# Layer 1 and conv1 as 64x64 tiles on crossed pairs of row chunks

### What is the reference?

```python
def _gn(v, G=32, eps=1e-5):
    B_, C_, H_, W_ = v.shape
    g = v.reshape(B_, G, C_ // G, H_, W_)
    m = jnp.mean(g, axis=(2, 3, 4), keepdims=True)
    s = jnp.var(g, axis=(2, 3, 4), keepdims=True)
    return ((g - m) / jnp.sqrt(s + eps)).reshape(v.shape)

x = x + _L0_conv_ref(_gn(x), ...)   # channel c shifted by its own (dh, dw), then a 64 x 64 matrix over channels, and a bias
x = x + _L1_conv_ref(_gn(x), K)     # one 3 x 3 kernel, the same for every channel
x = x + _L2_conv_ref(_gn(x), ...)   # below
x = x + _L3_conv_ref(_gn(x), ...)   # rfft2, high-pass mask, product with the spectrum of a 3 x 3 convolution 64 -> 64, irfft2, bias

def _L2_conv_ref(x, w1, b1, g1, be1, m1, v1, a_prelu, w2, b2, g2, be2, m2, v2):
    edge = _haar_edge(x)                                     # (3a - b - c - d) / 2 of each 2 x 2 block
    edge = jax.image.resize(edge, x.shape, method='bilinear')
    h = _bn(_conv3x3(x, w1, b1), g1, be1, m1, v1)            # conv1
    h = jnp.where(h > 0, h, a_prelu[0] * h)
    h = _bn(_conv3x3(h, w2, b2), g2, be2, m2, v2)            # conv2
    return x + h + edge
```

### Which lines change?

Layer 1 and conv1 are issued as 64 x 64 tiles. Chunk k is computed together with chunk k+7: the rows of chunks 7 to 13 are held with their two parities exchanged between the partition halves, so that the quarters that have 9 products in one chunk have 18 in the other. `crossed` issues the pair in two halves, in each of which a row half of the array feeds one bank at a time, with a wait on the first accumulation before the other row half adds to the same bank. conv1 reads across the border of the exchanged rows with a second, rolled weight matrix (`P1t`) and shorter matmuls. The steps of the spectrum are dealt out anew (4 with layer 1, 4 between, 11 with conv1), the splits and statistics likewise; the edge groups come after conv1 as one block, the small one of two rows first; conv3's chunk q goes beside conv2's chunk q. The leaky slope is one activation and a maximum in place of two activations and a sum.

```diff
-FFT_AT = 8
-FFT_L1 = K1 - FFT_AT
+MID = K0 // 2
+CROSSED = K0 // 2
+TWISTED = R * MID
+ORDER = [k + MID * lower for k in range(MID) for lower in range(2)] + [K1 - 1]
+PLACE = {k: n for n, k in enumerate(ORDER)}
+FFT_L1 = 4
 FFT_GAP = 4
-FFT_C1 = STEPS - FFT_L1 - FFT_GAP
-PAIRS = K1 + 2
+FFT_C1 = [1, 1, 2, 2, 2, 2, 1]
+PAIRS = K1 + 1
 L0_AT = 2
-HEAD = 6
+HEAD = 3
-GN0_AT = 7
+SPLIT3_WITH = 5
+SPLIT0_L1 = 4
+SPLIT0_C1 = 5
 GN1_AT = 9
-EDGE_AT = 5
+EDGE_VALUES = [0.375, 1.125, -0.125, -0.375]
...
+def twisted(s):
+
+    return int(TWISTED <= s < HALF)
+
+
+def runs(s0, n):
+
+    cuts = sorted({s0, s0 + n} | {c for c in (TWISTED, HALF) if s0 < c < s0 + n})
+    return [(a, b - a, twisted(a)) for a, b in zip(cuts, cuts[1:])]
...
+def split3_with(p):
+
+    return range(SPLIT3_WITH * p, min(SPLIT3_WITH * p + SPLIT3_WITH, K1))
+
+
+def split0_l1(p):
+
+    return range(SPLIT0_L1) if p == CROSSED - 1 else ()
+
+
+def split0_c1(j):
+
+    first = SPLIT0_L1 + SPLIT0_C1 * j
+    return range(first, min(first + SPLIT0_C1, K0))
+
+
+def steps_c1(j):
+
+    first = FFT_L1 + FFT_GAP + sum(FFT_C1[:j])
+    return range(first, first + FFT_C1[j])
...
+C1_TILES = {(0, 0): tile_products((0,)), (1, 0): tile_products((0, 1)), (0, 1): tile_products((0, 1)), (1, 1): tile_products((1,))}
...
-            def layer1(i, k, back):
+            def crossed(half, step, done, first, second, between=None):
+
+                ahead = [[len(first[rg][column]) for rg in range(2)] for column in range(2)]
+                one, two = max(ahead[0]), max(ahead[1])
+
+                def issue(terms, column, t, opens, closes, signal):
+                    for rg in range(2):
+                        column_terms = terms[rg][column]
+                        if t < len(column_terms):
+                            acc, lhs, rhs = column_terms[t]
+                            last = t == len(column_terms) - 1
+                            mm = nc.tensor.matmul(acc, lhs, rhs, start=opens and t == 0, stop=closes and last)
+                            if last:
+                                mm.then_inc(signal, 1)
+
+                for t in range(one):
+                    issue(first, 0, t, True, False, half[0])
+                    issue(first, 1, t, True, False, half[1])
+                issue(first, 1, one, True, False, half[1])
+                if between:
+                    between()
+                eng.wait_ge(half[0], step)
+                eng.sem_inc(tiled, 1)
+                for t in range(one + 1, two):
+                    issue(first, 1, t, True, False, half[1])
+                    issue(second, 0, t - one - 1, False, True, done)
+                issue(second, 0, two - one - 1, False, True, done)
+                eng.wait_ge(half[1], step)
+                eng.sem_inc(tiled, 1)
+                rest = max(len(second[rg][column]) for rg in range(2) for column in range(2))
+                for t in range(rest):
+                    issue(second, 1, t, False, True, done)
+                    issue(second, 0, two - one + t, False, True, done)
+
+            def layer1_terms(k, bank_of, rg):
+
+                s0, n = chunk(k)
+                columns = []
+                for column in range(2):
+                    to = column ^ twisted(s0)
+                    acc = bass.AP(bank_of, column * C * 512, [[512, C], [W, n], [1, W]])
+                    terms = []
+                    for dx, which, wp, rp in C2_TILES[rg, to]:
+                        m = (dx * 2 + which) * 128 + to * C
+                        rhs = at(A, ASIZE, [[ROW, n], [1, W]], FRONT + (s0 + which) * ROW + rp * PITCH + dx - 1, rg * C, C)
+                        terms.append((acc, PKw[rg * C:(rg + 1) * C, wp, m:m + C], rhs))
+                    columns.append(terms)
+                return columns
+
+            def layer1(i, p, back):
                 b = i - 1
-                s0, n = chunk(k)
-                if k == 0:
+                if p == 0:
                     eng.wait_ge(fl[1], due(i, 1, 1))
                     eng.wait_ge(pads, due(i, 3, 3))
                     if back:
                         eng.wait_ge(c2_ev, due(i - 1, K1, K1))
-                eng.wait_ge(lo[1], due(i, TC[1], min(k + 1, K0)))
-                if k >= CB:
-                    eng.wait_ge(l1_ev, due(i, K1, k - CB + 1))
-                terms = conv_terms(PKw, lambda which, dx, part: win(A, s0 - 1 + which, n, part, dx - 1))
-                for t, (lhs, rhs) in enumerate(terms):
-                    if back and k == 0 and t == len(terms) // 2:
-                        average(3, b, 0)
-                    mm = nc.tensor.matmul(bank(PS[k % CB], n * W), lhs, rhs, start=t == 0, stop=t == len(terms) - 1)
-                mm.then_inc(l1_mm, 1)
-
-            def conv1(i, k):
-                s0 = R * k
-                if k == 0:
-                    eng.wait_ge(fl[2], due(i, 1, 1))
+                eng.wait_ge(lo[1], due(i, TC[1], min(p + MID + 1, K0)))
+                if p >= 2:
+                    eng.wait_ge(l1_ev, due(i, K1, 2 * p - 2))
+                if p == CROSSED:
+                    products(bank(L1B[2 * p % 4], W),
+                             conv_terms(PKw, lambda which, dx, part: win(A, HALF - 1 + which, 1, part, dx - 1))).then_inc(l1_mm, 1)
+                    return
+                eng.sem_inc(tiled, 1)
+                upper = [layer1_terms(p, L1B[2 * p % 4], rg) for rg in range(2)]
+                lower = [layer1_terms(p + MID, L1B[(2 * p + 1) % 4], rg) for rg in range(2)]
+                crossed(l1_half, due(i, 2 * CROSSED, 2 * p + 2), l1_mm, [upper[0], lower[1]], [lower[0], upper[1]],
+                        (lambda: average(3, b, 0)) if back and p == 0 else None)
+
+            def conv1_terms(k, bank_of, rg):
+
+                s0, columns = R * k, []
+                for to in range(2):
+                    terms = []
+                    for which in range(2):
+                        for r0, n, twist in runs(s0 + which, R):
+                            pi = rg ^ twist
+                            acc = bass.AP(bank_of, to * C * 512 + (r0 - which - s0) * W, [[512, C], [W, n], [1, W]])
+                            for dx, tap, wp, rp in C1_TILES[pi, to]:
+                                if tap == which:
+                                    m = (dx * 2 + which) * 128 + to * C
+                                    rhs = at(A, ASIZE, [[ROW, n], [1, W]], FRONT + (r0 + 1) * ROW + rp * PITCH + dx - 1, rg * C, C)
+                                    terms.append((acc, (P1t if twist else P1w)[rg * C:(rg + 1) * C, wp, m:m + C], rhs))
+                    columns.append(terms)
+                return columns
+
+            def conv1(i, j):
+                if j == 0:
+                    eng.wait_ge(fl[2], due(i, FOLDS[2], 2))
                     eng.wait_ge(t2_zero, due(i, 2, 1))
-                if k == K0 - 1:
+                if j == CROSSED - 1:
                     eng.wait_ge(t2_zero, due(i, 2, 2))
-                eng.wait_ge(lo[2], due(i, TC[2], min(k + 2, K1)))
-                if k >= CB:
-                    eng.wait_ge(c1_act, due(i, 2 * K0, 2 * (k - CB + 1)))
-                products(bank(PS[k % CB]), conv_terms(P1w, lambda which, dx, part: win(A, s0 + which, R, part, dx - 1)))\
-                    .then_inc(c1_mm, 1)
+                eng.wait_ge(lo[2], due(i, TC[2], min(2 * j + 4, K1)))
+                if j >= 1:
+                    eng.wait_ge(c1_act, due(i, K0, 2 * j - 1))
+                eng.sem_inc(tiled, 1)
+                upper = [conv1_terms(j, PS[2 * j % CB], rg) for rg in range(2)]
+                lower = [conv1_terms(j + MID, PS[(2 * j + 1) % CB], rg) for rg in range(2)]
+                crossed(c1_half, due(i, 2 * CROSSED, 2 * j + 2), c1_mm, [upper[0], lower[1]], [lower[0], upper[1]])
...
             def edges(i, b, e, back):
 
+                if e == 0:
+                    eng.wait_ge(lo[2], due(i, TC[2], K1))
+                    eng.wait_ge(t2_zero, due(i, 2, 2))
                 if e >= 4:
-                    eng.wait_ge(ed_act, due(i, 5 * EDGES, 5 * (e - 4) + 5))
+                    if e < EDGES:
+                        eng.wait_ge(ed_act, due(i, 5 * EDGES, 5 * (e - 4) + 5))
                 elif back:
                     per = FFTS * (2 if e == 1 else 1)
                     eng.wait_ge(f_lo[e], due(b, per, per))
...
+                if e == 0:
...
+                    return
+                if e >= 2:
+                    eng.wait_ge(ed_half, due(i, 2 * UNITS, 2 * e - 2))
+                eng.sem_inc(tiled, 1)
+                upper = edge_terms(e, 0) if e < EDGES else [[], []]
+                lower = edge_terms(e - 1, 1) if e >= 2 else [[], []]
...
             def pair(i, b, q, fore, back):
 
-                a, a2, c, c2 = (k if on and 0 <= k < K1 else None for k, on in ((q, fore), (q - 1, fore), (q - 1, back), (q - 2, back)))
```

(148 more changed lines are left out.)

311 lines of the change are left out of this document (157 added, 154 removed).

### What does the profiler show before the change?

How to read it: one execution, slowest core, us unless ns; L and a number is a source line. 1 busy time by engine, 2 the same in 40 slices (tenths; PEclk the granted TensorE clock), 3 DMA queues, 4 the chain that set the end, 5 groups by cost and what they waited for, 6 DMA issues and landing times.

```text
span 8361.7 us, 242277 instructions
## 1 busy us (share of the span) xinstructions
PE 7915.9 (95%) x93440; PEld 4668.8 (56%) x93440; DVE 5436.3 (65%) x9877; ACT 4104.9 (49%) x8130; POOL 1969.6 (24%) x2286
## 2 busy tenths in 40 slices
PE   4999999999999999999999999999999999999996
PEld 2555555555555555555555555555555555555564
DVE  4766676666776666766666766667766666666653
ACT  2445554445554445544455544455544555444552
POOL 0222221222221222212222212222122222122221
PEclk9999999999999999999999999999999999999998
DMA  5455555655656555656555566556565555565534
GB/s 116 100 119 115 116 122 123 130 113 111 128 113 132 121 117 113 127 118 130 114 117 118 121 126 128 114 109 129 117 130 118 117 114 124 124 129 115 107 71 97
DMA packets 2001424, 983.31 MB, mean 118 GB/s; under 512 B 1966040, under 2 KB 1966793, under 8 KB 2000201
## 3 DMA queue, kind: packets, MB, share of 16 engines
q1 hardware_dynamic: 1722932, 841.36, 49.0%
q10 hardware_dynamic: 277266, 125.43, 7.3%
HBM read 544.12 MB, written 528.73 MB: 128 GB/s over the span
## 4 chain that ended last, share of the span: by engine, by line
PE 77%; DVE 9%; DMA 7%; issue 3%; ACT 2%; SPq 1%; ACTq 0%; DVEq 0%; POOL 0%; POOLq 0%
PE PS L493 33%; PE PS L639 19%; PE PS L634 11%; PE PS L539 9%; PE PS L578 5%; DMA rows<-stage 5%; DVE ST L1030 1%; DVE A L1074 1%; DVE stage L1074 1%; DMA planes<-rows 1%; DVE z L1151 1%; SPq L385 1%; DVE z L1165 1%; ACT stage L793 1%; DVE ystage L1170 1%
## 5 line engine op out<-in xcount | busy, mean ns | idle before, releaser
L639 PE MATMUL PS<-Hb,P2w 64*64 64x448 f16 x25920 | 1890.0, 342 | 6.6 <-PE PS L639 2.7
L634 PE MATMUL PS<-Y,P3w 64*64 64x448 f16 x25920 | 1820.7, 343 | 28.8 <-DMA Y<-rowsy 16.4
L539 PE MATMUL PS<-A,PKw 128*128 128x448 f16 x8640 | 1643.6, 346 | 61.9 <-issue 34.6
L493 PE MATMUL PS<-A,P1w 128*128 128x448 f16 x8064 | 1623.2, 354 | 15.9 <-DVE P1w L1103 15.9
L639 PEld LDWEIGHTS PS<-Hb,P2w 64*64 64x64 f16 x25920 | 1120.8, 105 | 596.9 <-issue 36.3
L793 ACT ACTIVATE last_tmp<-PS,PR 128x448 f32<-128x448 f32 (+1 forms) x480 | 295.1, 615 | 2215.1 <-PE PS L634 2215.1
L634 PEld LDWEIGHTS PS<-Y,P3w 64*64 64x64 f16 x25920 | 1040.6, 105 | 414.5 <-issue 130.6
L539 PEld LDWEIGHTS PS<-A,PKw 128*128 128x128 f16 x8640 | 805.2, 97 | 817.6 <-issue 69.3
L1138 DVE SCALAR_TENSOR_TENSOR X<-PS,PC,X 128x448 f32<-128x448 f32 (+1 forms) x480 | 316.6, 660 | 1413.4 <-PE PS L639 1413.4
L493 PEld LDWEIGHTS PS<-A,P1w 128*128 128x128 f16 x8064 | 752.9, 96 | 828.0 <-issue 64.8
L1030 DVE BATCH_NORM_STATS2 ST<-X 128x6 f32<-128x448 f32 (+1 forms) x1792 | 1045.9, 609 | 45.6 <-ACT X L793 26.1
(11 more groups left out here) (93 smaller groups left out, 8941.1 us busy)
## 6 DMA issues: line engine op xcount, KB each, us to landing
shifted<-stage SPq DMA_DIRECT2D x448, 232.0 KB, 4.5
planes<-rows SPq DMA_DIRECT2D x512, 203.0 KB, 3.8
moved<-shifted SPq DMA_DIRECT2D x2016, 50.8 KB, 2.2
A<-moved SPq DMA_DIRECT2D x441, 232.0 KB, 7.0
rowsy<-ystage SPq DMA_DIRECT2D x512, 199.5 KB, 3.4
X<-x SPq DMA_DIRECT2D x448, 224.0 KB, 4.2
Y<-rowsy ACTq DMA_DIRECT2D x352, 256.5 KB, 4.5
rows<-stage SPq DMA_DIRECT2D x384, 232.0 KB, 4.5
```

Of the source, the lines that this page charges most:

```text
L493: mm = nc.tensor.matmul(dst, lhs, rhs, start=opens and t == 0, stop=t == len(terms) - 1)
L539: mm = nc.tensor.matmul(bank(PS[k % CB], n * W), lhs, rhs, start=t == 0, stop=t == len(terms) - 1)
L634: mm = nc.tensor.matmul(acc, lhs, rhs, start=opens[0] and t == 0, stop=closes[0] and t == n1 - 1)
L639: mm = nc.tensor.matmul(acc, lhs, rhs, start=opens[1] and t == n1, stop=closes[1] and t == n1 + n2 - 1)
```

### How fast was the old version?

| what | before |
|---|---|
| median of three runs | 8361.56 us (8360.4 to 8367.3) |
| profiled execution: its time, its span | 8363.84 us, 8361.7 us |
| TensorE matmul busy | 7915.9 us, 95% |
| VectorE busy | 5436.3 us, 65% |
| ScalarE busy | 4104.9 us, 49% |
| GpSimd busy | 1969.6 us, 24% |
| mean granted TensorE clock | 0.989 |
| DMA | 983.31 MB, 118 GB/s |
| chain that ended last | PE 77%, DVE 9%, DMA 7%, issue 3% |

### Did it help?

New time over old: 1.0927, so slower.

The changed kernel takes 9140.04 us (median of four runs, 9135.57 to 9147.65) beside 8364.43 us for the kernel before: 1.0927 times as long, with a 95% interval of 1.0914 to 1.0940. Slower by about 776 us, where the forecast was 300 us faster.

What follows compares the result with a forecast made beforehand. TensorE was taken to bound the kernel; saving some 19.5 us per image, less about 4, about 5, 2 and 1 us coming back, left 7.5 to 10, about 280 us over 32 images: 8060 us, range 7830 to 8270.

Steps and rivals of the forecast that it cites:

- the list of what comes back: Per image, four costs set against the 19.5 us saving: about 4, about 5, 2 and 1 us.
- the fourth term: In conv1, two spectrum steps per pair load VectorE about as much as TensorE: 1 us per image.
- That TensorE bounds the kernel, and that a tile step costs as much as a full-array product: TensorE busy 95% of the span; layer 1 and conv1 pairs take 28 steps, not 36, at 0.194 us each.
- That TensorE's gain reaches the end of the kernel: Layer 1 and conv1 save some 19.5 us per image; net 7.5 to 10 us remain, about 280 us over 32 images.
- its strongest way to a slower kernel: Spectrum and edge waits twice as long and VectorE setting conv1's pace: about 8400 us; chance of slower 0.06.
- First: At the spectrum's start, TensorE arrives about 27 us after layer 1 began, not 34, and idles about 4 us per image.
- Second: Edge groups as a block: about 20 us until the fifth is copied out, against 15 us own work; about 5 us.
- Third: conv3 beside conv2 of the same number leaves half the array empty for one more step: 2 us per image.

Runs made afterwards that it cites:

- a third edit: Changed kernel with conv3's old partner, spectrum step 7 behind conv1's first pair, and one spectrum step behind the third pair, two behind the last: 9092.39 us.

### Why was the prediction wrong?

**The main cause of the outcome is the new order of work, not the tiles.** With the crossed tiles replaced by full-array products, the exchange of rows left out and everything else of the change kept, the kernel took 9350.5 us, 996 us over the kernel before; the tiles, put into that order, bring it to 9140.0 us. Of the 779 us by which the profiled span grew, 789 are TensorE's time not busy (446 to 1235 us), 396 are the half clock behind such waits (924 against 131 us of busy time at half clock), and -407 are TensorE's smaller work.

**The step that failed is the list of what comes back, and in it the fourth term most of all.** The prediction put it at 12 us per image in four terms; by the full-array run the order cost 996 us, 32 us for each of 31 images. The largest miss is the fourth term, two spectrum steps behind each conv1 pair for 1 us: conv1's stretch has 7.6 us of idle time and 11.0 us of busy time at half clock, of which half is loss, so some 13 us together, where it had neither before. Next come the stretch of conv2 with conv3, where conv3's new partner was put at 2 us and the stretch grew by 10.4, and the stretch of statistics ahead of conv1, for which nothing was forecast and which grew by 6.9 us, with a wait of 5.0 us for conv1's input. The half clock was in no term.

The runs divide the 786 us between 8354 (the kernel before, beside the experiments) and 9140 so:

| step from one kernel to the next | time | difference |
|---|---|---|
| kernel before | 8354 us | |
| edge groups as a block behind conv1, spectrum dealt 4, 4 and 11, conv3 beside conv2's chunk of the same number, second fold, splits and statistics dealt anew; chunks in natural order, one spectrum step per chunk at most | 8960.5 us | +606 |
| two spectrum steps after one another behind most second chunks | 9057.3 us | +97 |
| chunks k and k+7 one after the other, finished and evacuated together, four splits of input needed before conv1 in place of two | 9350.5 us | +293 |
| the crossed 64 x 64 tiles in place of full-array products | 9140.0 us | -210 |

The last row is some 220 us when each kernel is taken beside its own kernel before. One image in the same five kernels, by stretch (length, and TensorE's idle time in brackets; last, its work at full clock, which is its busy time with the part at half clock counted half; us, means of 25 images in the middle of each trace):

| kernel | layer 1 | statistics | conv1 | edge block | conv2 with conv3 | image | work |
|---|---|---|---|---|---|---|---|
| before | 65.1 (3.4) | 18.8 (4.7) | 79.2 (0.0) | in conv1 | 91.5 (0.6) | 254.5 (8.7) | 244.3 |
| natural order, one step per chunk | 56.6 (1.1) | 21.9 (7.0) | 71.4 (0.0) | 22.4 (4.3) | 100.7 (6.2) | 273.1 (18.6) | 243.9 |
| natural order, two steps behind most second chunks | 57.0 (1.2) | 21.9 (7.0) | 76.7 (3.5) | 19.5 (2.2) | 101.5 (8.7) | 276.7 (22.5) | 245.4 |
| crossed order, full array | 56.2 (0.8) | 25.8 (10.6) | 82.1 (6.0) | 20.5 (2.8) | 101.0 (7.5) | 285.5 (27.8) | 244.6 |
| changed kernel | 53.2 (3.7) | 25.7 (10.6) | 78.6 (7.6) | 20.1 (2.9) | 101.9 (8.6) | 279.4 (33.4) | 231.6 |

Three spectrum steps, some 8 us, moved from layer 1 to conv1 in all but the first. Without them, the first row of differences (606 us, 18.6 us per image) lies with about 9 us in conv2 with conv3, 7 us in conv1 with the edge block and 3 us in the statistics. That tells where the time went, not which of the edits took it: no run undid the edge block or the new dealing of the spectrum alone, and none gave the kernel in natural order conv3's old partner, so the division of the largest part of the loss by cause stays open.

Point by point:

**That TensorE bounds the kernel, and that a tile step costs as much as a full-array product**, held as far as the price goes. The steps of conv2 and conv3 start 0.19 us after each other as before. TensorE's timeline in the kernel before, one chunk of layer 1:

```profile
4169.54 3.62 PE L539 MATMUL PS<-A,PKw 128*128 128x448 f16 x18
4173.00 0.28 PE L522 MATMUL PS<-GN,AV 128*128 128x1 f32 x2
```

and after, one crossed pair:

```profile
4288.96 5.89 PE L580 MATMUL PS<-A,PKw 64*64 64x448 f16 x108
4294.78 0.38 PE L567 MATMUL PS<-GN,AV 128*128 128x1 f32 x2
```

From start to the start of what follows, a chunk took 3.46 us, so two took 6.92, and the pair took 5.82. The gain is 1.1 us per pair and not 1.4: the pair's 28 steps of 0.19 us make 5.3 us, and the waits between the halves and the change between tile sizes take the other 0.5, where 0.15 was forecast. conv1's seventh pair, whose rows lie on the border of the exchanged ones and which needs 162 matmuls in place of 108, many of them shorter, took 6.87 us and gained nothing. Over whole images TensorE's work at full clock fell by 13.0 us against full-array products in the same order (244.6 to 231.6), not by 19.5. The Trainium skill, "TensorEngine Tiling (Array Packing)", section Key Properties, says that a change of the tiling mode drains TensorE; no run here measured the drain alone.

**That TensorE's gain reaches the end of the kernel** did not hold: tiles against full-array products in the same order were worth 210 us, some 6.8 us for each of 31 images. Most of the rest ended in waits for engines that were no faster. The same page of the Trainium skill, section PSUM Bottleneck, says that tiling speeds up TensorE but not the evacuation of PSUM. The traces agree: in the same order TensorE was idle for 27.8 us per image with full-array products and for 33.4 us with the tiles.

**Fourth, 1 us for two spectrum steps behind each conv1 pair, because VectorE would be loaded about as much as TensorE**: the largest miss. It compared sums of busy time. VectorE had less to do than before (4881.9 against 5436.3 us) and was busy for 52.4 of conv1's 78.2 us in one image. What counted was the order in its queue. Its timeline in after, at the start of conv1:

```profile
4324.78 1.02 DVE L1245 SCALAR_TENSOR_TENSOR P1w<-M,GN,P1w 128x768 f16<-128x768 f32 x1
4325.71 1.01 DVE L1245 SCALAR_TENSOR_TENSOR P1t<-M1t,GN,P1t 128x768 f16<-128x768 f32 x1
4326.64 0.68 DVE L1216 SCALAR_TENSOR_TENSOR A<-X,GN,A 128x448 f16<-128x448 f32 x1
...
4329.85 1.87 DVE L1216 SCALAR_TENSOR_TENSOR A<-X,GN,A 128x448 f16<-128x448 f32 x3
```

and TensorE's, which stood from 4325.6 on:

```profile
4330.63 0.55 PE L580 MATMUL PS<-A,P1w 64*64 64x448 f16 x1 [5.03 <-DVE A L1216]
```

A pair made of chunk 0 and chunk 7 needs four splits and a second fold where one chunk needed two splits and one fold. The wait ahead of conv1 is 5.0 us in place of 0.4; in natural order, with the second fold but two splits, it is 1.35 us. In conv1 two chunks end at the same moment, their evacuations stand together in ScalarE's and VectorE's queues ahead of the spectrum's, and the second of two spectrum steps finds the first not yet evacuated: 7.6 us of idle time per image. The runs bear this out step by step: with full-array products in the crossed order conv1's stretch had 6.0 us of idle time, in natural order with two steps behind most second chunks 3.5 us, and in natural order with at most one step per chunk none, and no half clock either.

**The term that was left out is the clock.** No sum of the prediction has it, and its strongest way to a slower kernel ended at 8400 us without it. Time at half clock rose from 184 to 1133 us, which costs 12.9 us per image more than before, as much as the tiles saved on TensorE. With seven of the waits filled by products of constant weights the kernel took 8946.9 us, 193 us less, though TensorE had more to do. The Trainium skill, "TensorE: Matmul & The Clock Gate", section Part 1: The HAM clock gate, says that TensorE falls to half rate when it has been idle and has to be kept busy to stay at the full one. The trace agrees: 37 products of conv3 took 3.91 us behind a wait of 3.12 us, and 2.11 us else.

**First, 4 us of waiting for the spectrum's planes**: the trace has about 1.1 us per image (61.5 us in all, of which 26.7 are one wait, over 31 images). Oversized: TensorE came there 31.7 us after layer 1 began in one image in mid-run, and not after 27.

**Second, 5 us for the edge block**: about right in size, but by luck, since the wait lies elsewhere. TensorE entered conv2 with conv3 without the wait that was forecast (at 4147.04 us of the trace). It waited 2.1 us per image within the block for ScalarE's copies, and 2.7 us for conv3's first evacuation, which stands behind the last copies in ScalarE's queue (it starts at 4159.55, after copies for each of which ScalarE had waited 1.8 to 1.9 us for GpSimd). The half clock behind them was not reckoned.

**Third, 2 us for the half-filled step of conv3's new partner**: not there. TensorE's busy time in this stretch rose by 2.1 us in one image in mid-run (90.83 to 92.96), but that is the half clock; its work at full clock was 90.1 us per image against 90.8 before. The cost of the new partner was in waits. conv3 no longer runs one step longer than conv2, so layer 1 of the next image waits 3.15 us for conv2's last evacuation, and Y is wanted a step earlier, a wait of 3.0 us. Idle time in the stretch rose from 0.6 to 8.6 us and the half clock took 3.2 us; the stretch grew by 10.4 us.

**Could the waits have been taken away one by one?** Hardly, as far as was tried. With conv3's old partner back the kernel took 9124.9 us, no gain clear of the noise: its waits went, but waits for the spectrum's planes and for layer 0's input by DMA grew from 61.5 and none to 114.0 and 56.8 us, and two steps in each image ran at half the tiles, because a chunk with exchanged rows and one without load the same column of tiles. With one spectrum step moved behind conv1's first pair it took 9126.9 us, no gain either, and with both and a third edit together 9092.4 us.

### What carries over to other kernels?

A faster form on the engine that bounds a kernel is worth what it saves less what its own needs do to the order of work; here the exchange of rows forced pairs and pairs forced four splits ahead of conv1, and edge groups in a block, a new dealing of the spectrum and a new partner for conv3 came with them, and that cost 996 us for a saving of 210. Whether the crossing needed the last three is shown only for conv3's partner (under the crossing the old one took 4.5 us more work of TensorE per image, as much as it saved in waits), and in natural order the three took the larger part of the loss, 606 us. Ask of every new unit of work how many inputs it needs before its first instruction and how many results it leaves at once, and look at the queues of the other engines at that moment; a comparison of busy times says nothing about it (VectorE's fell by 10%). And price a wait of TensorE at more than its length, since the work after it may run at half the clock: here 24.7 us of idle time more per image brought 12.9 us of half clock with them.

### What did the runs show of the hardware?

TensorE's idle time of 2 to 3 us was followed by the lower clock in two of three cases (48 of 74), and idle time of 0.4 to 2 us in none of 171. Work put into such waits was paid back: the kernel with 93 more products per image was 193 us faster. Products on quarters of the array ran four at a time only where all four quarters had work: at the full clock, the same 36 products of conv2 took 1.91 us in one step and 3.62 us in another, with no wait in front of either.
